# Cross attention of the first tile moved ahead of the attention units in every queue, with 22 units of maxima in front instead of 24

### What is the reference?

```python
scores = jnp.einsum('bihd,bjhd->bhij', Q, K) * inv_sqrt_dk
scores = scores + jnp.einsum('bihd,ijd->bhij', Q, rel_k) * inv_sqrt_dk
attn = jax.nn.softmax(scores, axis=-1)
ctx = jnp.einsum('bhij,bjhd->bihd', attn, V) + jnp.einsum('bhij,ijd->bihd', attn, rel_v)
x = _layernorm(x + (ctx.reshape(B, S, D) @ Wo.T + b_o))
...
scores = jnp.einsum('bqh,bkh->bqk', q, k) / jnp.sqrt(jnp.float32(H))
scores = jnp.where(mask == 0, jnp.float32(-1000000000.0), scores)
attn = jax.nn.softmax(scores, axis=-1)
x = _layernorm(x + (jnp.einsum('bqk,bkh->bqh', attn, v) @ Wo.T + bo))
...
h = jax.nn.silu(_tlin(x, w1_w, w1_s)) * _tlin(x, w2_w, w2_s)
h = _gelu(_tlin(h, h1_w, h1_s)); h = _gelu(_tlin(h, h2_w, h2_s))
x = _layernorm(x + _tlin(h, w3_w, w3_s))
```

### What does the change do?

`AHEAD` is 22. The first five sets of maxima are turned in bank 7, outside `natural`, and the later ones in bank 2, now before the distance products in the loop. `copy_values` stands before the exponentials of its unit instead of after them, and the turns and keeps of the values move by up to one unit. The cross attention of tile 0 uses banks 0 and 1, waits for fewer keeps of values, and its steps stand ahead of the unit's own work in the queues of TensorE and ScalarE; their places move by up to two units. The lower parts of the first hidden weights are computed by GpSimd instead of VectorE.

```diff
--- before.py
+++ after.py
@@ -84,7 +84,7 @@
 
 LAG = 2
 POTH = LAG + 1
-AHEAD = 24
+AHEAD = 22
 REL_GROUPS = 10
 
 
@@ -97,7 +97,9 @@
 
 PE_RV = (16, 17)
 
-TURN_BANK = (7, 2, 2, 2, 2, 0, 2, 7)
+TURN_BANK = (7, 2, 2, 2, 2, 2, 2, 7)
+
+EARLY_SHIFTS = (AHEAD - 1) // G
 
 
 def bank_of(what, n):
@@ -288,8 +290,11 @@
 
         BANKS = ((0, 1, 2, 7), (3, 4, 5, 6))
 
-        XS_BANKS, PT_BANKS, CT_BANK, XO_BANK = ((2, 1), (5, 6)), ((0, 2), (3, 4)), (1, 5), (0, 6)
+        XS_BANKS, PT_BANKS, CT_BANK, XO_BANK = ((0, 1), (5, 6)), ((0, 1), (3, 4)), (0, 5), (1, 6)
         NORMS = [(0, 0), (1, 0), (0, 1), (1, 1), (2, 0), (2, 1)]
+
+        def shift_bank(n):
+            return 7 if n < EARLY_SHIFTS else 2
 
         def positions(f, b, h):
             return q_st[:, f, h, :, :, b].rearrange("p e k -> p (e k)")
@@ -473,7 +478,10 @@
 
             def turn_shift(n):
                 pe.wait_ge(negm_done, n + 1)
-                turn(ps[0:2 * H, 2, 0:P], negm[:, n].rearrange("p e h -> p (e h)"), ident).then_inc(negm_turned, 1)
+                if 1 <= n < EARLY_SHIFTS:
+                    pe.wait_ge(negm_copied, n)
+                turn(ps[0:2 * H, shift_bank(n), 0:P], negm[:, n].rearrange("p e h -> p (e h)"),
+                     ident).then_inc(negm_turned, 1)
 
             def natural(u):
                 f, b, g = unit(u)
@@ -492,7 +500,7 @@
                     last.then_inc(nat_ready, 1)
                 if u >= 1:
                     pe.wait_ge(dist_read, u)
-                if g == 0 and u >= G:
+                if g == 0 and u // G > EARLY_SHIFTS:
                     turn_shift(u // G - 1)
                     pe.wait_ge(negm_copied, u // G)
                 for k in range(K4):
@@ -518,6 +526,7 @@
                 pe.wait_ge(exp_near, q + 1)
                 if q == 0:
                     pe.wait_ge(far_valued, 2)
+                    pe.wait_ge(negm_copied, EARLY_SHIFTS)
                 if g == 0 and q >= G:
                     pe.wait_ge(pv_kept if TURN_BANK[q // G - 1] == 7 else pv_copied, q // G)
                 for side in range(2):
@@ -536,11 +545,7 @@
                 if n == 1:
                     pe.wait_ge(dist_read, UNITS)
                     pe.wait_ge(negm_copied, 2 * B)
-                elif n == 5:
-                    pe.wait_ge(qT_copied, 1)
-                elif n == 6:
-                    pe.wait_ge(xs_max, 1)
-                elif n < 5:
+                if n >= 1:
                     pe.wait_ge(pv_kept, n)
                 for g in range(G):
                     last = mm(ps[:, TURN_BANK[n], g * K4 * VC:(g + 1) * K4 * VC], pvc[:, g * P:(g + 1) * P],
@@ -595,6 +600,8 @@
 
             def turn_x(layer, f):
 
+                if layer == 1 and f == 0:
+                    pe.wait_ge(pv_kept, 2 * B - 1)
                 for b in range(B):
                     t = 4 * f + b
                     pe.wait_ge(xn_done, 4 * NORMS.index((layer, f)) + b + 1)
@@ -609,8 +616,6 @@
             def cross_scores(f):
 
                 pe.wait_ge(qT_copied, f + 1)
-                if f == 0:
-                    pe.wait_ge(pv_kept, 5)
                 for b in range(B):
                     t = 4 * f + b
                     last = mm(ps[:, XS_BANKS[f][b // 2], b % 2 * S:(b % 2 + 1) * S], qT[:, t * P:(t + 1) * P],
@@ -619,8 +624,6 @@
                         last.then_inc(xs_ready, 1)
 
             def turn_probabilities(f, n):
-                if f == 0:
-                    pe.wait_ge(pv_kept, 6 + n)
                 for b in range(2 * n, 2 * n + 2):
                     t = 4 * f + b
                     pe.wait_ge(xs_exp, t + 1)
@@ -723,38 +726,41 @@
                     relative(REL_FIRST + u)
                 elif REL_FIRST + u == 2 * REL_GROUPS:
                     cross_projection()
+                if u % G == 0 and u >= G:
+                    turn_shift(u // G - 1)
             for q in range(UNITS):
+                if q == 25:
+                    attention_out(0)
+                if q == 28:
+                    cross_q(0)
+                if q == 31:
+                    turn_probabilities(0, 1)
                 scores(q)
                 if q + AHEAD == UNITS:
                     turn_shift(2 * B - 1)
-                if q == 23:
-                    attention_out(0)
-                if q == 25:
-                    turn_x(0, 0)
-                if q == 26:
-                    cross_q(0)
                 if q == G + LAG:
                     turn_values(0)
                 if q + AHEAD < UNITS:
                     natural(q + AHEAD)
                 if q >= LAG:
                     values(q - LAG)
-                if 11 <= q < 30 and q % G == 3:
-                    turn_values(q // G - 1)
+                if q == 11 or 12 <= q < 30 and q % G == 2:
+                    turn_values(1 if q == 11 else q // G - 1)
                 if q in PE_RV:
                     relative_values(0, PE_RV.index(q))
-                if q == 22:
+                if q == 24:
                     turn_heads(0)
-                if q == 26:
+                if q == 27:
+                    turn_x(0, 0)
+                if q == 28:
                     cross_scores(0)
                 if q == 30:
-                    turn_values(6)
                     turn_probabilities(0, 0)
-            turn_probabilities(0, 1)
+            turn_values(6)
+            cross_values(0)
             values(UNITS - 2)
-            cross_values(0)
+            cross_out(0)
             values(UNITS - 1)
-            cross_out(0)
             turn_values(2 * B - 1)
             relative_values(1, 1)
             relative_values(1, 0)
@@ -846,7 +852,7 @@
                 act.wait_ge(negm_turned, n + 1)
                 if n >= 2:
                     act.wait_ge(negm_cut, n - 1)
-                run(nmT[:, n % 2, :], ps[0:2 * H, 2, 0:P], ACT.Copy).then_inc(negm_copied, 1)
+                run(nmT[:, n % 2, :], ps[0:2 * H, shift_bank(n), 0:P], ACT.Copy).then_inc(negm_copied, 1)
 
             def probabilities(q):
                 f, b, g = unit(q)
@@ -939,37 +945,37 @@
 
             for n in range(2 * REL_GROUPS):
                 copy_relative(n)
-                if (n + 1 - REL_FIRST) % G == 0 and n >= G:
-                    copy_shift((n + 1 - REL_FIRST) // G - 1)
+                if (n - REL_FIRST) % G == 0 and n > REL_FIRST:
+                    copy_shift((n - REL_FIRST) // G - 1)
                 if n == 14:
                     copy_gate_weights()
             copy_cross_values()
-            copy_shift(AHEAD // G - 2)
+            copy_shift(EARLY_SHIFTS - 1)
             for q in range(UNITS):
-                if q % G == 0 and q + AHEAD <= UNITS:
+                if (q + AHEAD) % G == 0 and q + AHEAD <= UNITS:
                     copy_shift((q + AHEAD) // G - 1)
+                if q > G and q % G == LAG - 1:
+                    copy_values(q // G - 1)
+                if q == 23:
+                    copy_heads(0)
                 if q == 26:
+                    copy_x(0, 0)
+                if q == 27:
                     copy_q(0)
+                if q == 29:
+                    cross_exp(0, 0)
+                    cross_exp(0, 1)
+                    copy_probabilities(0, 0)
+                if q == 30:
+                    copy_probabilities(0, 1)
                 probabilities(q)
-                if q >= G and q % G == LAG - 1:
-                    copy_values(q // G - 1)
                 if q in PE_RV:
                     copy_relative_values(0, PE_RV.index(q))
-                if q == 22:
-                    copy_heads(0)
-                if q == 25:
-                    copy_x(0, 0)
-                if q == 28:
-                    cross_exp(0, 0)
-                if q == 29:
-                    cross_exp(0, 1)
                 if q == 30:
-                    copy_probabilities(0, 0)
+                    copy_context(0)
+            copy_values(2 * B - 1)
             copy_hidden_weights(0, 0)
-            copy_probabilities(0, 1)
             copy_hidden_weights(0, 1)
-            copy_context(0)
-            copy_values(2 * B - 1)
             copy_relative_values(1, 1)
             copy_relative_values(1, 0)
             copy_x(1, 0)
@@ -1115,7 +1121,13 @@
                 c = slice(part * HID, (part + 1) * HID)
                 gp.tensor_tensor(g_part[1][:, c], g_whole[:, c], g_part[0][:, c], ALU.subtract).then_inc(gates_cut, 1)
 
-            for n in range(AHEAD // G - 1):
+            def lower_hidden_weights(layer, part):
+                pool.wait_ge(h_upper_set[layer], part + 1)
+                c = slice(part * 2 * HID, (part + 1) * 2 * HID)
+                gp.tensor_tensor(h_part[layer][1][:, c], h_whole[layer][:, c], h_part[layer][0][:, c],
+                                 ALU.subtract).then_inc(h_cut[layer], 1)
+
+            for n in range(EARLY_SHIFTS):
                 cut_shift(n)
                 if n == 2:
                     lower_gate_weights(0)
@@ -1135,20 +1147,22 @@
```

(37 more changed lines are left out.)

### Where does the old version spend its time?

How to read it: one execution, slowest core, us unless ns; L and a number is a source line. 1 busy time by engine, 2 the same in 40 slices (tenths; PEclk the granted TensorE clock), 3 DMA queues, 4 the chain that set the end, 5 groups by cost and what they waited for, 6 DMA issues and landing times.

```text
span 252.9 us, 4804 instructions
## 1 busy us (share of the span) xinstructions
PE 201.8 (80%) x1906; PEld 148.7 (59%) x1906; DVE 165.1 (65%) x353; ACT 125.7 (50%) x197; POOL 89.3 (35%) x149
## 2 busy tenths in 40 slices
PE   1962978777898788992969699666798999889990
PEld 0442755555465666672837576444576888568790
DVE  6994899998999956379674557768354052622505
ACT  2530665772055588554455971544479324564220
POOL 6540022360876474427784222341700020000303
PEclk9995799999579999997699979999799999999998
DMA  5799778401000000050400040200000000000101
GB/s 153 218 226 221 194 191 247 146 3 31 0 5 0 3 18 18 3 165 5 134 34 0 3 166 4 83 0 3 0 0 0 3 1 0 0 0 3 43 0 41
DMA packets 13774, 14.95 MB, mean 59 GB/s; under 512 B 1592, under 2 KB 10936, under 8 KB 13368
## 3 DMA queue, kind: packets, MB, share of 16 engines
q1 hardware_dynamic: 13560, 13.86, 18.9%
q10 hardware_dynamic: 192, 0.79, 1.5%
HBM read 12.34 MB, written 2.29 MB: 58 GB/s over the span
## 4 chain that ended last, share of the span: by engine, by line
DVE 40%; PE 39%; ACT 10%; issue 4%; DMA 3%; SPq 1%; POOL 1%; POOLq 0%; DVEq 0%; ACTq 0%
PE ps L686 13%; DVE mq L1227 13%; PE ps L575 4%; DVE R L1250 4%; DVE mr L1230 3%; DVE q_st L1181 3%; DVE catt L1277 3%; DMA q_st<-q_way 2%; PE ps L530 2%; DVE relt L1265 2%; PE ps L511 2%; PE ps L470 2%; PE ps L671 2%; DVE ps L1247 2%; PE ps L546 2%
## 5 line engine op out<-in xcount | busy, mean ns | idle before, releaser
L1227 DVE TENSOR_REDUCE mq<-ps 128x2 f32<-128x512 f32 x64 | 41.0, 683 | 6.1 <-PE ps L490 6.1
L686 PE MATMUL ps<-hid,h_upper 128*128 128x512 f32 x128 | 42.2, 411 | 3.3 <-DVE hid L1372 1.6
L1090 POOL TENSOR_SCALAR rstd<-mv 128x2 f32<-128x2 f32 x12 | 3.8, 314 | 78.5 <-DVE mv L1320 78.1
L686 PEld LDWEIGHTS ps<-hid,h_upper 128*128 128x128 f32 x128 | 23.7, 193 | 10.9 <-DVE hid L1372 3.0
L857 ACT ACTIVATE poth<-ps 128x512 f32<-128x512 f32 x32 | 19.0, 593 | 21.5 <-DVE ps L1247 18.2
L490 PE MATMUL ps<-k_st,q_st 128*128 128x256 bf16 x128 | 26.2, 310 | 3.2 <-DVE mq L1227 2.5
L686 PE MATMUL ps<-hid,h_lower 128*128 128x512 f32 x64 | 25.3, 395 | 0.0
L842 ACT ACTIVATE R<-ps 128x1024 f32<-128x1024 f32 x16 | 16.1, 1025 | 15.7 <-PE ps L470 15.7
L1250 DVE TENSOR_TENSOR R<-ps,R 128x512 f32<-128x512 f32 x32 | 21.9, 685 | 0.3
L511 PE MATMUL ps<-flat,k_st 128*128 128x128 bf16 x256 | 22.0, 234 | 0.0
L1075 POOL COPY flat<-q_st 128x512 bf16<-128x512 bf16 x32 | 21.3, 671 | 0.0
(11 more groups left out here) (146 smaller groups left out, 423.0 us busy)
## 6 DMA issues: line engine op xcount, KB each, us to landing
k_st<-k_way SPq DMA_DIRECT2D x18, 128.0 KB, 2.9
h_whole<-in_h SPq DMA_DIRECT2D x2, 1024.0 KB, 4.9
q_st<-q_way SPq DMA_DIRECT2D x12, 128.0 KB, 3.3
q_way<-q_part SPq DMA_DIRECT2D x4, 192.0 KB, 4.1
k_way<-k_part SPq DMA_DIRECT2D x4, 192.0 KB, 3.9
k_st<-k_way ACTq DMA_DIRECT2D x6, 128.0 KB, 4.9
slide<-in_relv SPq DMA_DIRECT2D x1, 768.0 KB, 5.4
xT_sb<-in_xT SPq DMA_DIRECT2D x2, 256.0 KB, 3.6
```

The source lines that it names most:

```text
L686: last = mm(ps[:, BANKS[f][o], :], h_part[layer][m][:, c:c + P], hid[f][:, layer, a, k, :], start=(k == 0 and n == 0), stop=(k == NO - 1 a ...
L1227: v.tensor_reduce(mq[:, at, h:h + 2], ps[:, n % 2, :].rearrange("p (h j) -> p h j", h=2), AX.X, ALU.max).then_inc(nat_read, 1)
```

### What were the times without the change?

| what | value |
|---|---|
| median of 3 runs | 255.8 us (254.56 to 256.0) |
| the profiled execution | 254.72 us, its span 252.9 us, granted clock 0.928 |
| busy time in the span | TensorE 201.8, VectorE 165.1, ScalarE 125.7, GpSimd 89.3 us |
| first and last `add_relative` of the loop | 68.8 and 145.5 us |
| 80 to 100 us, busy | TensorE 16.50, VectorE 15.55, ScalarE 13.62 us |
| 110 to 120 us, busy | TensorE 5.54, VectorE 9.79, ScalarE 5.11 us |
| 120 to 150 us, busy | TensorE 25.46, VectorE 17.75, ScalarE 19.35 us |

### Faster or slower?

New time over old: 0.9723, so faster.

The changed kernel takes 248.22 us (median of 4 runs, 247.78 to 248.65) against 255.28 us (4 runs, 254.56 to 256.0). The ratio is 0.9723, with a 95% interval from 0.9684 to 0.9763. The span of the profiled execution went from 252.9 to 246.9 us, and its granted clock from 0.928 to 0.95. All ratios here are to the kernel before on the same chip in the same session, whose median was 255.3 to 256.7 us; a difference in us between kernels of different sessions holds that change too, and the ratios do not.

The account below looks back on a forecast made before the run. No single engine but the order in its queues was taken to bound the kernel; 1.8 + 2.2 + 3.0 - 1.6 = 5.4 us of gain gave 250.5 us, between 246.8 and 255.2 us in 8 cases of 10.

Parts of the forecast that it names:

- The rival that was feared: Cross steps ahead of units: ScalarE and TensorE wait three or four times for 1.5 to 2 us, 257.5 us; slower 0.12.
- That takes away the waits of 0.89 and 0.90 us: TensorE's waits for ScalarE's copy of bank 7: the copy ahead of the exponentials removes them, a gain of 1.8 us together.
- TensorE's wait of 2.18 us at 142.8 us: TensorE waiting for the copy of bank 7: the earlier copy takes this wait away, a gain of 2.2 us.
- Of the 4.46 us at 119.3 I expect nothing, since VectorE is full there: TensorE's wait for the copy of bank 7: no gain expected, since the path runs through the full VectorE.
- Of the 4.41 us I count 3.0: VectorE's wait for unit 27's scores behind cross attention products: units fill the cross attention's latency, a gain of 3.0 us.
- The cost of 0.8 us for the later division: Heads of tile 0 divided one unit later: costs about 0.8 us of VectorE.
- at about 65 us whatever stands in front: GpSimd's finish of the flattened queries: with 22 units in front the first scores wait for it, costing another 0.8 us.
- The wait of VectorE for the first scores: With 22 units in front, first scores wait for GpSimd's flattened queries, finished at about 65 us: a cost of 0.8 us.
- That the end moves with the relative values of tile 1: Relative values of tile 1 and the network start behind all the gains, so the kernel's end moves with them.
- a possible cost: Work moved from VectorE to GpSimd, at 148 to 151 us: gains nothing beside the path, may slow VectorE a little.

### Why was the prediction right in direction and size, and where it was wrong?

The kernel was forecast at 250.5 us, between 246.8 and 255.2 us, and took 248.22 us, 2.8% less than before. Direction and range were right, and the place of the gain, between the heads of tile 0 and the relative values of tile 1, was named. The sum, 255.8 less 5.4 us, is 250.4 us. That it came so near is in part luck: 1.8 us were counted that are not seen, 2.2 us by an estimate were left out, and 3.2 us that were lost in the network were not counted either.

**The main cause is the order in which TensorE meets the cross attention of tile 0.** Its heads and most of its steps now stand one or two units later, so that ready units go ahead of them while their inputs are made. With the heads and cross attention alone put back to their old places the kernel took 259.83 us, 11.6 us more; with products that nobody reads in three waits of that kernel, which brought the clock from 0.66 to 1.00 between 140 and 150 us, it still took 256.77 us. From the scores of unit 18 to the relative values of tile 1 that filled kernel took 42.49 us at a clock of 0.96, and the changed one 37.17 us at 1.00: 5.3 us, of which by an estimate 1.7 us at most are the clock's. That it is the later unit fits a run with the steps behind the unit's work, whose ratio to the kernel before was 0.9708, like the 0.9723 of the change itself; as two of its four executions took 253 us, whether the place ahead of that work helps too is not shown. The rival that was feared, each step placed ahead making TensorE and ScalarE wait 1.5 to 2 us for the norm and masks (257.5 us), came only in part and cost little: ScalarE waited 1.65 us for the turned heads and 1.89 us for the turned x, but TensorE's own waits there were 0.69 us for the copied heads, 0.25 us for the normed rows and 0.69 us for the copied x.

**The early copy of bank 7 is needed with it, and mostly for the clock.** With it put back behind the exponentials (the late copy) the kernel took 258.23 us, and with two pairs of useless products in the two waits of 2.32 us, 250.41 us. In the stretch just named the late copy cost 3.2 us by its waits (40.38 less 37.17 us, both at a clock of 1.00) and 7.9 us more unfilled, where the clock was 0.79. The parts do not add up: with either of the two put back the kernel is slower than the kernel before (ratios 1.0171 and 1.0099). The gains of 11.6 and 10.0 us are those over kernels in which the rest of the change stands.

**"That takes away the waits of 0.89 and 0.90 us" was right, but the 1.8 us counted for them are not seen.** These are TensorE's waits for the copy at 92 and 98.5 us; one of 0.26 us is left. The changed kernel leads by 2.11 us at the scores of unit 18, but 1.66 us of that were there at the first flattened queries, ahead of the loop. From these queries to those scores the kernel before took 44.30 us, the changed one 43.85 us, and the two with the late copy, one of them filled, 43.04 and 43.41 us, no more than with the early one (the granted clock from 62.8 to 88 us was 0.80 before, 0.89 after, 0.93 and 0.86 in these two). TensorE's wait of 2.18 us at 142.8 us, which was counted in full, became 0.26 us at 132.8 us.

**"Of the 4.46 us at 119.3 I expect nothing, since VectorE is full there" is the step that failed.** This is TensorE's wait for the copy at 119.3 us. VectorE was full, but TensorE had ready units to work on: the wait is 0.49 us now, TensorE works 9.64 instead of 6.95 us beside VectorE, and 60 matmuls fewer are left when the heads are ready. A unit is 24 matmul records and 1.12 us of TensorE in the timeline, so two units more were done by then, an estimate of 2.2 us that the sum lacked. The reason given would have held at the old places: there, with the copy early, TensorE waited 0.50 us for the copy and then 2.70 us for VectorE's divided heads. It is the turn of the heads two units later that lets the units fill this time.

**"Of the 4.41 us I count 3.0" had the mechanism right and the size uncertain.** VectorE waited there for the scores of unit 27, which stood behind the cross attention's products. Unit 27 is added at 126.51 instead of 136.16 us, without that wait. The whole way from the turned heads to the relative values of tile 1 went from 32.7 to 26.0 us; the terms for it, 2.2 and 3.0 less 0.8 for the later division, gave 4.4 of these 6.7 us. The cost of 0.8 us for the later division is not seen: the lead grew from 2.11 to 2.66 us up to the turned heads.

**That GpSimd finishes the flattened queries "at about 65 us whatever stands in front" was wrong.** The first of them began at 62.87 instead of 64.53 us. VectorE, full of maxima up to there, waited 5.1 us in three waits for TensorE and no longer 6.1 us in seven; that this comes from turning the maxima outside the unit's distance products was not tried by itself. The wait of VectorE for the first scores came, with 1.02 us where 0.8 were counted.

**That the end moves with the relative values of tile 1 held for two thirds.** A lead of 9.3 us there was 6.1 us at the end. The subtractions for the hidden weights on GpSimd stretched a pair of VectorE's normed rows from 0.60 to 4.71 us, which the prediction had named as a possible cost; the lead at the first gate was 0.6 us less (9.29 less 8.73). The rest went at the first gates and the first hidden products, which ran at a lower clock than before: 0.50 from 154 to 157 us against 1.00 at the gates, and 0.64 from 172 to 180 us against 0.86 from 174 to 186 us at the hidden products. That the subtractions on VectorE would be better is not borne out: with them put back there the kernel took 249.59 us, since they wait 5.58 us for ScalarE ahead of the norm.

**The clock was not in the sum at all.** In the kernel before it was 0.86 and 0.89 over the two stretches from 109 to 153 us, 1.00 after the change. A count of the time at the low level gives 0.22 x 32.66 = 7.2 us in the second and half of it, 3.6 us, as lost. But useless products in two waits of the kernel before, of 4.46 and 2.18 us, won back 0.9 us only (ratio 0.9947, 0.9908 to 0.9987, that is 1.4 us). From the scores of unit 18 to the relative values of tile 1 they brought the clock from 0.88 to 0.96 and the time from 44.35 to 43.71 us, where the change brought it to 37.17 us; at the heads, what ran faster met the next wait, for ScalarE's copy of them. In the execution traced, which took 257.67 us, the clock was 0.83 from 160 to 190 us, where it was 0.94 without the products, so a part of the gain was lost there. So the clock explains little of the step from the kernel before, and most of the loss where the copy alone is put back. What the two fewer units in front and the new banks did by themselves was not tried.

The Trainium skill, page "TensorE: Matmul & The Clock Gate", section "HAM oscillation — how this bites in real kernels", describes a kernel in which waits for DMA of some 3 to 5 us bring the array back to half rate burst after burst. The trace of the kernel with the late copy shows the like after shorter waits, so the measurement decides here: from each wait of 2.32 us on, the granted clock was 0.64 and 0.57 over 10 and 12 us.

### What carries over to other kernels?

Place a step of a long dependent chain as many units later in an in-order queue as its input needs to be made, and try it one or two units on either side: a step that waits holds up ready work, here for 4.41 us at one unit. A wait in which another engine is full is not worthless: ask whether the waiting engine could do work that it will owe later, and whether the next step in its queue lets it. Put each part of a change back alone: here the kernel with either of two parts missing was slower than the one with neither. And before a wait is blamed or excused, fill it with useless work and time that: it tells the wait from the clock that it costs, and here the answer was 7.8 us in one kernel and 0.9 us in another.

### What did the hardware show beside this?

- In the kernel with the late copy the clock fell only after TensorE had begun to work again: the two waits of 2.32 us ended at 113.93 and 128.31 us, and the granted clock was 0.50 in every us from 115 to 125 and from 129 to 138 us. In the kernel before it fell within the wait of 4.46 us, to 0.50 from 118 us, 1.3 us before the wait ended. The first gates ran at 1.00 after an idle time of 2.08 us in the kernel before and at 0.50 after 1.69 us in the changed one: the length of the last idle time alone did not decide it.
- Two operations of VectorE of 128x128 in SBUF, 0.3 us each alone, took 4.71 us beside two subtractions of 128x1024 on GpSimd that took 4.70 us; each took 2.39 to 2.40 us, as long as one subtraction. The Trainium skill, page "SBUF — State Buffer", section "SBUF: two separate sides", says that the port pair that both share is locked for a whole instruction when VectorE's is in a two-port mode or has two inputs in SBUF, and that the one that starts later blocks. The trace agrees: GpSimd started first, at 145.48 us against 145.55, and the pair on VectorE ended at 150.26 us, 0.08 us after the two subtractions; which mode VectorE's operations were in no row shows. The subtractions took 2.37 us each on GpSimd, and 1.23 us each on VectorE in the kernel before.
